# Ten one-hot picked tables for eight, one engine for the one-hots, a new order of tiles

### What does this kernel compute?

```python
e = jnp.stack([tbl_0[ids[:, 0]], tbl_1[ids[:, 1]], ..., tbl_25[ids[:, 25]]], axis=1)  # 512 x 26 x 128
combined = jnp.concatenate([dense[:, None, :], e], axis=1)                            # 512 x 27 x 128
interactions = jnp.einsum('bfd,bgd->bfg', combined, combined)
iu0, iu1 = np.triu_indices(27, k=1)
z = jnp.concatenate([dense, interactions[:, iu0, iu1]], axis=1)                       # 512 x 479
h = jnp.concatenate([z, dense], axis=1)                                               # 512 x 607
h = jnp.maximum(h @ W_top1 + b_top1, 0.0)                                             # 512 x 512
h = jnp.maximum(h @ W_top2 + b_top2, 0.0)                                             # 512 x 256
y = h @ W_top3                                                                        # 512 x 1
```

### What does the change do?

Ten tables are picked in place of eight: the two more have 1,250 rows, so their pair has ten chunks in three units, and 16 tables are left to gather (64 indirect DMAs). VectorE makes all 42 one-hots, in a ring of seven buffers; ScalarE's two instructions for a one-hot go. The second unit is loaded before `dense`, and `dense` is turned after the second unit. All groups of tiles 0 and 1 are turned among the picks (eight groups). From the ninth group on, VectorE copies every second group out of PSUM. Tile 3's last four tables are two groups of two. TensorE's order of tiles behind the picks is written out: products and layers of tiles 0 and 1 first, then tile 2 among tile 3's groups, then tile 3. Five dummy matmuls ahead of the picks go; five and eight are put in further on. The banks of `ps_g` are named to fit. The diff, cut:

```diff
-NPICK = 8
-KC = 8
+NPICK = 10
 HALF = 4
 RAW = 4
 SPLIT_SLOTS = 3
-MASKS = 5
+MASKS = 7
 RING = 6
 WARM = 4
-WARM_AGAIN = 5
+WARM_MOVING = 5
+WARM_WAITING = 8
...
+    KCS = [table.shape[0] // 125 for table in picked[::2]]
+    KP = picked[0].shape[0] // KCS[0]
...
-    GROUPS = [(a, min(a + TG, NT)) for a in range(0, NT, TG)]
-    NG = len(GROUPS)
+    GROUPS = []
+    for t in range(TILES):
+        cuts = list(range(0, NT, TG)) + [NT]
+        if t == TILES - 1:
+            cuts.insert(-1, NT - TG // 2)
+        GROUPS += [(t, a, b) for a, b in zip(cuts, cuts[1:])]
...
+    UNITS = [(k, c, min(c + HALF, KCS[k])) for k in range(PAIRS) for c in range(0, KCS[k], HALF)]
...
-        TURN_AFTER = {u: u - 1 for u in range(1, UNITS)}
+        TURN_AFTER = {1: 1, 2: 2, 3: 3, 4: 4, 5: 5, 7: 6, 8: 7, 9: 8}
...
+
+        def copied_by_dve(step):
+
+            return step > EARLY and step % 2 == 1
...
             load_unit(0)
+            load_unit(1)
             sp.dma_start(dense_sb[:], dense.rearrange("(t p) d -> p t d", p=P)).then_inc(dense_in, 16)
-            for u in range(1, UNITS):
+            for u in range(2, len(UNITS)):
                 load_unit(u)
...
+            def mask(w):
+                k = max(n for n in range(PAIRS) if FIRST_CHUNK[n] <= w)
                 if w >= MASKS:
-                    v = w - MASKS
-                    dve.wait_ge(chunk_used, v // DVE_MASKS * KC + v % DVE_MASKS + 1)
-                dve.tensor_scalar(masks[:, w % MASKS], pick_ids[:, 2 * k:2 * k + 2], row_no[:, c:c + 1], None,
-                                  ALU.is_equal).then_inc(masks_dve, 1)
+                    dve.wait_ge(chunk_used, w - MASKS + 1)
+                dve.tensor_scalar(masks[:, w % MASKS], pick_ids[:, 2 * k:2 * k + 2], row_no[:, w:w + 1], None,
+                                  ALU.is_equal).then_inc(masks_ready, 1)
...
+            mask(0)
+            mask(1)
+            table_rest(0)
+            mask(2)
+            mask(3)
+            keep_ids(5)
+            keep_ids(7)
+            table_rest(1)
+            for u in range(1, len(UNITS)):
+                k, first, end = UNITS[u]
                 if first == 0:
                     dve.wait_ge(pick_ids_act, kept(IDS_ACT, k))
                     dve.wait_ge(pick_ids_dve, kept(IDS_DVE, k))
-                table_rest(u)
-                for c in range(first, end):
-                    mask(k, c)
-                if u == 1:
+                if u + 1 < len(UNITS):
+                    table_rest(u + 1)
+                for w in range(unit_end(u - 1), unit_end(u)):
+                    mask(w)
+                if u == 3:
+                    keep_ids(9)
+                if u == 4:
                     dve.memset(gram[:], 1.0).then_inc(pads_ready, 1)
...
+            spread_part(0, 0)
+            spread_part(0, 1)
+            to_xt(9)
+            spread_part(1, 0)
+            spread_part(1, 1)
+            to_xt(11)
+            spread_part(2, 0)
+            spread_part(2, 1)
+            to_xt(13)
+            to_xt(15)
+            to_xt(17)
+            spread_part(3, 0)
+            spread_part(3, 1)
...
-            def last_mask(k):
...
-                act.wait_ge(pick_ids_dve, kept(IDS_DVE, k))
-                act.activation(distance[:], pick_ids[:, 2 * k:2 * k + 2], ACT.Abs,
-                               bias=neg_row_no[:, KC - 1:KC]).then_inc(distance_ready, 1)
...
+            for u in range(len(UNITS)):
+                k, first, end = UNITS[u]
+                if u + 2 < len(UNITS):
                     hi(u + 2)
-                if u % 2:
-                    if u + 1 < UNITS:
-                        last_mask(u // 2 + 1)
-                    picked_to_xt(u // 2)
+                if u == 1:
+                    act.wait_ge(transposed, 1)
+                    act.copy(dense_t[:], ps_t[:, 0])
+                    for t in range(TILES):
+                        last = act.copy(xt[:, t, :, :, 0], ps_t[:, 0, t].rearrange("p (j s) -> p j s", j=NQ))
+                    last.then_inc(xt_act, 1)
+                if u == 2:
+                    keep_ids(8)
+                if end == KCS[k]:
+                    picked_to_xt(k)
                 if u in TURN_AFTER:
-                    to_xt(*divmod(TURN_AFTER[u], NG))
+                    to_xt(TURN_AFTER[u])
             act.wait_ge(small_in, 32)
...
+            spread_part(0, 0)
+            spread_part(0, 1)
+            spread_part(1, 0)
+            to_xt(10)
+            spread_part(1, 1)
+            relu1(0)
+            relu2(0)
+            to_xt(12)
+            keep_y(0)
+            relu1(1)
+            spread_part(2, 0)
+            relu2(1)
+            spread_part(2, 1)
+            keep_y(1)
+            to_xt(14)
+            relu1(2)
+            to_xt(16)
+            relu2(2)
+            keep_y(2)
+            spread_part(3, 0)
+            spread_part(3, 1)
...
-            for i in range(WARM_AGAIN):
-                pe.matmul(ps_g[:, 0, 0, 0:P], ident[:], ident[:], start=True, stop=True)
-            pe.wait_ge(dense_in, 16)
-            for t in range(TILES):
-                last = pe.transpose(ps_t[:, 0, t], dense_sb[:, t], ident[:])
-            last.then_inc(transposed, 1)
+            pe.wait_ge(pick_ids_act, 3)
+            spread_ids(6)
+            spread_ids(7)
+
+            def warm(n):
+
+                for i in range(n):
+                    pe.matmul(ps_g[:, 1, 0, 0:P], ident[:], ident[:], start=True, stop=True)
...
-            for u in range(UNITS):
+            for u in range(len(UNITS)):
                 if u == 0:
                     pick_first()
-                    pe.wait_ge(pick_ids_act, 3)
-                    spread_ids(6)
-                    spread_ids(7)
                 else:
                     pick(u)
+                if u == 1:
+                    pe.wait_ge(dense_in, 16)
+                    for t in range(TILES):
+                        last = pe.transpose(ps_t[:, 0, t], dense_sb[:, t], ident[:])
+                    last.then_inc(transposed, 1)
+                    pe.wait_ge(pick_ids_act, 4)
+                    spread_ids(8)
+                    pe.wait_ge(pick_ids_dve, 2)
+                    spread_ids(9)
                 if u in TURN_AFTER:
-                    t, g = divmod(TURN_AFTER[u], NG)
-                    turn(t, g, g + 1)
+                    turn(TURN_AFTER[u])
+
             products(0, 0)
...
+            layer1(0, 0, 1)
+            products(0, 1)
+            turn(9)
+            products(1, 0)
+            layer1(0, 1, 2)
+            products(1, 1)
+            turn(10)
+            warm(WARM_MOVING)
+            layer1(0, 2, PC + 1)
+            turn(11)
+            layer1(1, 0, 1)
+            layer2(0)
+            layer1(1, 1, 2)
+            turn(12)
+            layer3(0)
+            layer1(1, 2, PC + 1)
+            products(2, 0)
+            layer2(1)
+            layer1(2, 0, 1)
+            products(2, 1)
+            layer3(1)
+            turn(13)
+            layer1(2, 1, 2)
+            turn(14)
+            layer1(2, 2, PC + 1)
+            turn(15)
+            layer2(2)
+            turn(16)
+            layer3(2)
+            warm(WARM_WAITING)
+            turn(17)
+            products(3, 0)
+            layer1(3, 0, 1)
+            products(3, 1)
+            layer1(3, 1, PC + 1)
+            layer2(3)
+            layer3(3)
...
-    small = [i for i in range(nf - 1) if sizes[i] == min(sizes)]
-    picked = small[:NPICK]
+    picked = sorted(range(nf - 1), key=lambda i: sizes[i])[:NPICK]
```

More of the change, by code:

```diff
@@ L59, in dlrm_tower @@
     TG = 4
-    GROUPS = [(a, min(a + TG, NT)) for a in range(0, NT, TG)]
-    NG = len(GROUPS)
+    GROUPS = []
[4 more added lines that the diff above has]
+        GROUPS += [(t, a, b) for a, b in zip(cuts, cuts[1:])]
     PARTS = 2
     PART = Q // PARTS
-    STEPS = 2 * PARTS
-    BANKS = 4
     PAIRS = NP // 2
-    UNITS = PAIRS * (KC // HALF)
-    DVE_MASKS = KC - 1
-    assert D == P and PC == PAIR_CHUNKS and NP % 2 == 0 and KC == 2 * HALF
+    UNITS = [(k, c, min(c + HALF, KCS[k])) for k in range(PAIRS) for c in range(0, KCS[k], HALF)]
+    FIRST_CHUNK = [sum(KCS[:k]) for k in range(PAIRS + 1)]
+    assert D == P and PC == PAIR_CHUNKS and NP % 2 == 0 and all(table.shape[0] == KP * KCS[i // 2]
+                                                               for i, table in enumerate(picked))
     with ExitStack() as ctx:
@@ L83, in dlrm_tower @@
         which = sb("which", [NP, NP], F32R)
-        row_no = sb("row_no", [KP, KC])
-        neg_row_no = sb("neg_row_no", [KP, KC])
+        row_no = sb("row_no", [KP, sum(KCS)])
         table = sb("table", [KP, RAW, 2, HALF, D])
@@ L88, in dlrm_tower @@
         table_lo = sb("table_lo", [KP, SPLIT_SLOTS, 2, HALF, D], F32R)
-        distance = sb("distance", [KP, 2, B])
-        masks = sb("masks", [KP, MASKS + 1, 2, B], F32R)
+        masks = sb("masks", [KP, MASKS, 2, B], F32R)
```

(220 more changed lines are left out.)

49 lines of the change are left out of this document (21 added, 28 removed).

### What did one profiled run look like?

One profiled execution on the slowest core, in us unless ns is written; L12 is line 12 of the kernel. 1 busy time (PEld: TensorE's weight loads), 2 busy tenths in 40 slices (PEclk: granted clock), 3 DMA queues, 4 the chain that ended last, 5 costly groups with the idle time before them and its releaser, 6 DMA issues.

```text
span 123.7 us, 3513 instructions
## 1 busy us (share of the span) xinstructions
PE 98.7 (80%) x1494; PEld 82.8 (67%) x1494; DVE 52.3 (42%) x125; ACT 73.3 (59%) x152; POOL 73.6 (60%) x81
## 2 busy tenths in 40 slices
PE   5999919999999998475899966999156289966693
PEld 5698517888888887355798744997034179966591
DVE  1393099996979950563005360044600000292011
ACT  4534099599999954976507899058922320493020
POOL 2797878878778778787878777777778300001000
PEclk9999996899999999965799999999977855999999
DMA  1899926558992212221312222222222100000000
GB/s 29 245 264 282 267 78 201 158 182 190 376 331 56 53 42 64 50 69 47 79 44 65 50 56 68 57 54 50 61 57 65 48 0 5 0 5 7 15 0 1
DMA packets 7422, 11.67 MB, mean 94 GB/s; under 512 B 2294, under 2 KB 3478, under 8 KB 7407
## 3 DMA queue, kind: packets, MB, share of 16 engines
q1 hardware_dynamic: 5070, 6.72, 18.5%
q0 software_dynamic: 2336, 4.73, 14.7%
HBM read 11.23 MB, written 0.00 MB: 91 GB/s over the span
## 4 chain that ended last, share of the span: by engine, by line
POOL 58%; issue 18%; PE 11%; DMA 6%; DVE 4%; SPq 1%; ACT 0%
POOL rows L237 58%; PE ps L592 4%; DVE gram L268 3%; DMA rows<-tbl,ids_sb 3%; PE ps_g L592 2%; PE ps_g L609 2%; DMA gram<-side 2%; DMA ids_sb<-ids 1%; PE ps_g L563 1%; SPq L182 1%; DVE side L269 1%; PE ps_t L538 1%; SPq L187 0%; PE ps L622 0%; DVE h L338 0%
## 5 line engine op out<-in xcount | busy, mean ns | idle before, releaser
L237 POOL DMA_INDIRECT rows<-tbl,ids_sb x72 | 72.2, 1003 | 23.2 <-issue 21.6
L268 DVE COPY gram<-ps_g 26x64 f32<-26x64 f32 x64 | 13.8, 216 | 48.2 <-PE ps_g L563 47.2
L381 ACT COPY xt<-ps_t 128x512 f32<-128x512 f32 (+1 forms) x20 | 21.8, 1114 | 11.0 <-PE ps_t L538 10.8
L523 PE MATMUL ps_g<-masks,table_hi 125*128 125x512 f32 x56 | 23.4, 418 | 2.7 <-DVE masks L287 2.7
L525 PE MATMUL ps_g<-masks,table_lo 125*128 125x512 f32 x56 | 22.8, 408 | 0.0
L538 PE MATMUL ps_t<-ident,rows 128*128 128x128 f32 x72 | 13.3, 312 | 9.6 <-DMA rows<-tbl,ids_sb 9.5
L287 DVE TENSOR_SCALAR masks<-pick_ids,row_no 125x1024 fp32r<-125x1024 f32 x28 | 19.8, 761 | 0.1
L538 PEld LDWEIGHTS ps_t<-ident,rows 128*128 128x128 f32 x72 | 9.4, 157 | 12.1 <-DMA rows<-tbl,ids_sb 10.5
L523 PEld LDWEIGHTS ps_g<-masks,table_hi 125*128 125x128 f32 x56 | 11.1, 198 | 5.3 <-issue 3.1
L563 PE MATMUL ps_g<-xt 128*26 128x27 f32 x1024 | 12.6, 195 | 2.6 <-issue 1.5
L268 ACT COPY gram<-ps_g 26x64 f32<-26x64 f32 x64 | 13.1, 205 | 2.3 <-PE ps_g L563 1.4
(11 more groups left out here) (53 smaller groups left out, 90.1 us busy)
## 6 DMA issues: line engine op xcount, KB each, us to landing
table<-tbl SPq DMA_DIRECT2D x16, 224.0 KB
rows<-tbl,ids_sb POOLq DMA_INDIRECT x72, 3.0
w_sb<-w_pairs SPq DMA_DIRECT2D x1, 1024.0 KB, 8.3
h<-w_dense SPq DMA_DIRECT2D x1, 512.0 KB, 5.8
w_sb<-w SPq DMA_DIRECT2D x1, 512.0 KB, 9.3
table<-tbl SPq DMA_DIRECT2D x16, 26.0 KB
dense_sb<-dense SPq DMA_DIRECT2D x1, 256.0 KB, 4.3
gram<-side SPq DMA_DIRECT2D x12, 15.0 KB
```

The lines of the kernel that those rows point to most:

```text
L237: pool.indirect_dma_start(out=rows[:, step % RING, f - a, :], out_offset=None, in_=tables[f], in_offset=bass.IndirectOffsetOnAxis(ap=ids_s ...
L268: copy(gram[Q * q:Q * q + NF - 1, t % 2, :, s0:s0 + PART], block_j[:, G0 + q::NQ])
L381: act.copy(xt[:, t, :, :, 1 + a:1 + b].rearrange("p j s f -> p f j s"), ps_t[:, step % 2, 0:b - a].rearrange("p f (j s) -> p f j s", j=NQ) ...
L523: pe.matmul(ps, table_hi[:, u % SPLIT_SLOTS, i, x], masks[:, slot, i], start=(c == 0), stop=False)
```

### How long did it take before?

| | |
|---|---|
| median of 3 runs | 125.19 us |
| the profiled execution's own time | 125.47 us |
| its span in the trace | 123.7 us |
| TensorE (PE) busy | 98.7 us, 80% |
| VectorE (DVE) busy | 52.3 us, 42% |
| ScalarE (ACT) busy | 73.3 us, 59% |
| GpSimd (POOL) busy | 73.6 us, 60% |
| largest shares of the chain that ended last | POOL 58%, issue 18%, PE 11%, DMA 6% |
| mean granted TensorE clock | 0.917 of full speed |

### Faster or slower?

The kernel now needs 12.5% more time.

The kernel after takes 140.74 us (median of 4 runs, 140.10 to 142.48) against 125.18 us before (median of 4 runs): a ratio of 1.1255, with a 95% interval of 1.1161 to 1.1350. It is slower by 12.6%; 119 us was forecast. Some executions of a kernel are over 1.5% slower than its fastest; the ratios, and from here on the differences between variants, are of the faster executions alone (140.65 us for the kernel after, 125.17 us for the kernel before).

What follows compares the result with a forecast made beforehand. TensorE's queue, no longer GpSimd's gathers, was to bound the kernel: last group turned near 98.5 us, plus a 19 us tail, is 117.5 us of span, and with 1.5 us to the median 119 us, between 115 and 123.5 us.

Steps and rivals of the forecast that it cites:

- keeps pace just about: In the picks, VectorE needs 4.3 us for a unit's masks and rest, against TensorE's 4.1 us; picks end at 54.5 to 56 us.
- The slower case that it named: In the picks, VectorE falls behind and TensorE's clock drops: 5.2 us a unit, picks end at 67 us, about 129 us; 0.07 slower.
- The bound passes from the gathers to TensorE's queue: Before tile 3's last group: TensorE's queue lets it be turned near 98.5 us, though the last rows land near 89 us.
- the 10.4 us: In GpSimd's gathers: eight fewer at 1.3 us each take away 10.4 us, most of it lost in TensorE's queue.
- The queue behind the picks: TensorE from the picks to tile 3's last group: products, layers, eight groups, dummies and waits, about 43 us.
- The dummies: Dummy matmuls on TensorE behind the picks, before tile 3's last group: 3 us.
- The tail: From tile 3's last group to the end: without tile 2's layer 1 (4.8 us) it shrinks from 24.3 to about 19 us.
- the picks' growth: In the picks on TensorE: ten more chunks cost about 9.5 us, and a wait of 2.68 us goes.

### Why was the prediction wrong?

**Main cause.** The kernel after is 12.6% slower first of all because VectorE made the rest of each table (`table_lo`, what the rounding to `table_hi` leaves) a unit ahead of the one-hots. That rest waits for ScalarE's rounded table, which stands behind ScalarE's copies of the finished pair out of PSUM, which wait for TensorE; and the one-hots that TensorE needs next stand behind the rest. With only this order put back the kernel took 129.83 us and not 140.65 us: 10.8 of the 15.5 us lost. With VectorE's order kept and ScalarE's rounding put ahead of its copies it took 135.96 us. The prediction said that VectorE "keeps pace just about", from 4.3 us of work for a unit against TensorE's 4.1 us. That was right as work: with the order put back the picks (the matmuls that look the small tables up with one-hots) ended at 53.5 us, where 54.5 to 56 us was forecast. The failed step is that it summed busy times and did not follow which instruction stands behind which in VectorE's and ScalarE's queues; the picks ended at 65.2 us, 11.7 us later; 9.7 us of that are waits for one-hots, and behind one of them the granted clock was 0.57 for 4 us. The slower case that it named, a VectorE with too much work, had the picks end at 67 us; that this is near 65.2 us is luck, as VectorE stood idle 12.5 us waiting for `table_hi`. The 129 us given for that case is also less than its own terms add up to: 67 + 43 + 19 + 1.5 = 130.5 us.

**The bound passes from the gathers to TensorE's queue: right.** The last gather starts at 87.0 us, and TensorE never waits for rows. So the 10.4 us by which eight gathers fewer were to end sooner do not show in the time.

**The queue behind the picks: mis-sized.** Forecast 43 us up to the last group, with 3 us of dummies and 7 us of waits. In the run with the order put back and no dummies it was still 104.4 - 53.4 = 51 us. The six bursts of products of tiles 0 to 2, with their stops, took about 15 us there, where 8.1 us was forecast at 2.7 us a tile, and layer 1 ran partly at half clock (24 matmuls of tile 2 in 4.58 us). The rate was read from quarters of a tile that ran between layers, and did not hold for whole bursts in close order. The trace of the kernel before already showed this for tile 0, whose 256 records took from 48.75 to 53.7 us:

```profile
52.46 1.23 PE L563 MATMUL ps_g<-xt 128*26 128x27 f32 x98 [1.50 <-issue]
```

Computing every burst twice cost 3.5 to 3.9 us for each more burst, of which 1.6 us are busy matmuls and 1.4 us issue waits. The Trainium skill (Runtime: NRT & Kernel Launch, section "Instruction fetch mechanics") has instructions refilled in blocks of 16 KiB, 256 instructions, and calls the cost of crossing a block mostly hidden. The size agrees with the eight more 16 KB transfers for 2,048 more instructions. The cost, if the stops are these transfers, does not: TensorE stood still for 2.1 us in a doubled burst, and the measurement decides.

**The dummies: counted, and real.** The prediction had them at 3 us. Without them, with the order put back, the kernel took 127.59 us and not 129.83 us, 2.2 us less.

**The tail: mis-sized.** From tile 3's last group to the end, 24.3 us before, about 19 us was forecast; it was 139.0 - 113.2 = 25.8 us. The prediction took tile 2's layer 1 out of it (4.8 us), as the change does, and kept the rest as it was. But the rest got longer. In the kernel before, the stretch from that group to the end of the products took 8.8 us with 5.8 us of tile 2's layer 1 in it; in the kernel after it took 9.0 us without, because TensorE stood still 0.8 and 2.35 us around the first burst of products, ran the next matmuls at half clock, and did eight matmuls of tile 3's layer 1 (2.08 us) in this stretch that stood behind it before. The granted clock was 0.50 from 117.5 to 134 us, where it had been 1.00 from 107 to 123 us before, and the last 24 matmuls of layer 1 took 5.40 us against 2.94 us. With dummies in the two waits of the last tile (and none elsewhere) they took 2.94 us again. The Trainium skill (TensorE: Matmul & The Clock Gate, Part 1) names the same two levels, 1.2 and 2.4 GHz; the 0.50 and 1.00 of the granted clock agree. What the dummies in the waits are worth in time the ratios leave open.

**What is left.** With the order put back and no dummies the kernel is still 1.4% slower than before (1.0136, 1.0059 to 1.0213). In its trace the picks end 5.5 us later than in the kernel before (53.4 against 47.9 us), the stretch up to the last group takes as long (51.0 against 51.5 us), and the tail is 2.4 us shorter (21.9 against 24.3 us). So the picks' growth is not paid for: where TensorE had waited for gathered rows, its own queue now fills the time.

### What carries over to other kernels?

When a producer is moved a step ahead, follow the wait one full turn through every engine's queue: an instruction blocks all behind it in its queue, so a rest of 1.2 us that nobody needs yet can hold up a one-hot of 0.7 us that TensorE is waiting for. Sums of busy time for each engine only tell how fast the loop could be. A rate read from short bursts holds for short bursts, and an idle TensorE may run its next matmuls at half clock.

### What did the runs show of the hardware?

- Small matmuls issued without a break (83 records of products in 0.5 us) ran at full clock for at most 252 records, 2.3 us, before TensorE stood still, for up to 2.5 us. In a doubled burst the stops stood 128 matmuls and their 128 weight loads apart, and doubling all bursts added one 16 KB transfer for each 256 more instructions and 3.5 to 3.9 us for each more burst.
- Sixteen records of dummy matmuls ahead of a burst did not save the clock: after the 2.35 us stop inside the burst it was granted at half for 16 us, the 24 matmuls behind it at 5.40 us. Dummies inside the waits themselves kept it at 1.00 (24 matmuls in 2.94 us).
